# Latent attention with a mixture of experts on one core: queries made turned, by pairs of heads

### What is the reference?

```python
xn = _layernorm(x)
q = rmsnorm(xn @ q_a_w.T, q_a_ln_w) @ q_b_w.T          # 16 heads of 128 (nope) + 64 (rope)
c_kv, k_rope = split(xn @ kv_a_w.T)                    # 64 latent + 64 rope
kv = rmsnorm(c_kv, kv_a_ln_w) @ kv_b_w.T
q_rope = q_rope * cos + rotate_half(q_rope) * sin      # the same for k_rope
scores = (q_nope @ k_nope.T + q_rope @ k_rope.T) * SCALING, causal, softmax
out = attn @ v @ o_w.T
return x + out * silu(ffn(xn))                         # 8 experts, 256 -> 1024 -> 256, erf gelu
```

### Which lines change?

The operands of the query product are exchanged: 128 columns of the weights are stationary, and the 512 turned query latents of a sequence move. A product now holds 128 features of two heads by 512 tokens: one of rope features and one of nope features for each pair of heads, so there are as many products and columns as before, and no turning of queries. Rope is applied on partitions: ScalarE copies the rope product to `rope_rows`, four transfers on the SP queue write it to `rope_swap` with the halves of each head changed over, and GpSimd multiplies both by turned tables and adds them into `qt`, 64 partitions for each head. ScalarE copies the nope product into the other 64 partitions, and the high and low parts are then made from `qt` in SBUF. The second head of a pair has its rope features first, so the keys are kept in two orders, with one more transpose and wider copies for every tile of latents. The turned tables are made at the end of `front`, where the first two pairs' queries are also made; their rotations there pass from VectorE to GpSimd.

```diff
+ROPE_STEP, NOPE_STEP, LAG_ROTATE, LAG_ADD = -18, -10, 3, 1
+QUERY_H, QUERY_L = (-5, -5), (-4, -4)
...
+def swap_rope_rows(sp, keep, copied, n):
+    sp.wait_ge(*copied)
+    half = ROPE // 2
+    for first in range(0, P, ROPE):
+        for a, b in ((first, first + half), (first + half, first)):
+            sp.dma_start(keep["rope_swap"][a:a + half, n % 2, :], keep["rope_rows"][b:b + half, n % 2, :]) \
+                .then_inc(keep["s_swapped"][n % 2], 16)
+def rotate(engine, keep, n):
+    rows, swap = keep["rope_rows"][:, n % 2, :], keep["rope_swap"][:, n % 2, :]
+    engine.wait_ge(keep["s_swapped"][n % 2], 4 * 16 * (n // 2 + 1))
+    engine.tensor_tensor(rows, rows, keep["cos_turned"][:, :], ALU.mult)
+    engine.tensor_tensor(swap, swap, keep["sin_turned"][:, :], ALU.mult).then_inc(keep["s_query_products"], 1)
+def add_rotated(engine, keep, copied, n):
...
+    engine.tensor_tensor(qt[KV_LORA:, n % 2, 0, :], rows[KV_LORA:], swap[KV_LORA:], ALU.add)         .then_inc(keep["s_first_turned"], 1)
+    engine.wait_ge(keep["s_first_turned"], n + 1)
+    engine.tensor_tensor(qt[0:ROPE, n % 2, 1, :], rows[0:ROPE], swap[0:ROPE], ALU.add).then_inc(keep["s_queries_turned"], 1)
+    engine.wait_ge(keep["s_queries_turned"], n + 1)
+def query_hi(act, keep, n, hh):
+    act.wait_ge(keep["s_queries_turned"], n + 1)
+    act.copy(keep["qt_h"][:, n % 2, hh, :], keep["qt"][:, n % 2, hh, P:]).then_inc(keep["s_queries_hi_made"], 1)
+def query_lo(dve, keep, n, hh):
+    dve.wait_ge(keep["s_queries_hi_made"], 2 * n + hh + 1)
+    dve.tensor_tensor(keep["qt_l"][:, n % 2, hh, :], keep["qt"][:, n % 2, hh, P:], fp(keep["qt_h"][:, n % 2, hh, :]),
+                      ALU.subtract).then_inc(keep["s_queries_split"], 1)
...
+    pe.transpose(ps[:, 2 * P:3 * P], keep["keys"][:, t % 2, 0:HW], ident[:, :])
+    return pe.transpose(ps[:, 3 * P:4 * P], keep["keys"][:, t % 2, KV_LORA:], ident[:, :])
+def queries(pe, keep, ps, b, j, which):
+    cols = slice((2 * j + which) * P, (2 * j + which + 1) * P)
...
+    pairs = ((wq_h[:, 0, cols], qlt_h[:, 0, :]), (wq_l[:, 0, cols], qlt_h[:, 0, :]), (wq_h[:, 0, cols], qlt_l),
+             (wq_h[:, 1, cols], qlt_h[:, 1, :]), (wq_l[:, 1, cols], qlt_h[:, 1, :]))
+    for i, (w, a) in enumerate(pairs):
+        ins = pe.matmul(ps[:, :], w, a, start=(i == 0), stop=(i == len(pairs) - 1))
...
+def copy_rope(act, keep, ps, n):
+    return act.copy(keep["rope_rows"][:, n % 2, :], ps[:, :])
+def copy_nope(act, keep, ps, n):
+    act.copy(keep["qt"][0:KV_LORA, n % 2, 0, :], ps[0:KV_LORA, :])
+    return act.copy(keep["qt"][ROPE:, n % 2, 1, :], ps[ROPE:, :])
-def low_query_turns(dve, keep, ps, g, j):
-    return dve.tensor_tensor(keep["qt_l"][:, g % 2, j, :], ps[:, P:], fp(keep["qt_h"][:, g % 2, j, :]), ALU.subtract)
...
+        for j in range(PAIRS):
+            if b > 0 or j > 1:
+                first = UNITS * b + 2 * TILES * j
+                timed += [(max(first + ROPE_STEP, 0), ("rope", b, j)), (first + NOPE_STEP, ("nope", b, j))]
...
                     sp.dma_start_transpose(turned[:, h % 4, 0:SPAN, :], split[:, h % 2, 0, :]) \
                         .then_inc(s_hi_turned[h % 2], 16)
+                    if n % 2 == 0:
+                        swap(n // 2 + 3)
                     sp.wait_ge(s_lo, 4 + 2 * (n + 1))
...
+                    pe.wait_ge(keep["s_queries_split"], 2 * n + hh + 1)
```

More of the change, by code:

```diff
@@ L141, in build @@
         keep.update(
[L143 to L156, removed]
+            keyt_h=sb("keyt_h", [P, 2, 2, SEQ], FP32R),
+            keyt_l=sb("keyt_l", [P, 2, 2, SEQ], FP32R),
+            qlt_h=sb("qlt_h", [P, 2, 2, SEQ], FP32R),
+            qlt_l=sb("qlt_l", [P, 2, SEQ], FP32R),
+            keyt_f=sb("keyt_f", [P, 2, 2, P]),
+            cos_turned=sb("cos_turned", [P, SEQ]),
+            sin_turned=sb("sin_turned", [P, SEQ]),
+            rope_rows=sb("rope_rows", [P, 2, SEQ]),
+            rope_swap=sb("rope_swap", [P, 2, SEQ]),
+            qt_h=sb("qt_h", [P, 2, 2, SEQ - P], FP32R),
+            qt_l=sb("qt_l", [P, 2, 2, SEQ - P], FP32R),
+            qt=sb("qt", [P, 2, 2, SEQ]),
             raw=sb("raw", [P, 2, LATENT]),
             q_lat=sb("q_lat", [P, 2, 2 * P]),
[L160 removed]
+            keys=sb("keys", [P, 2, HW + KV_LORA]),
             values=sb("values", [P, 2, KV_LORA]),
             lat=sb("lat", [P, 2 * TILES, 2, KV_LORA], FP16),
[L163 removed]
             cos=sb("cos", [P, TILES, ROPE]),
             sin=sb("sin", [P, TILES, ROPE]),
[L167 removed]
+            turn=sb("turn", [P, 2, ROPE]),
         )
@@ L227, in normed @@
     engine.wait_ge(keep["s_latents_hi_made"], done + 1)
-    engine.tensor_scalar(keys[:, t % 2, 0:KV_LORA], raw[:, t % 2, Q_LORA:Q_LORA + KV_LORA], rms, None, ALU.mult)
+    for first in (0, HW):
+        engine.tensor_scalar(keys[:, t % 2, first:first + KV_LORA], raw[:, t % 2, Q_LORA:Q_LORA + KV_LORA], rms, None,
+                             ALU.mult)
     src = raw[:, t % 2, Q_LORA + KV_LORA:]
-    engine.tensor_tensor(turn[:, t % 2, 0, :], src, cos[:, t, :], ALU.mult)
-    engine.tensor_tensor(turn[:, t % 2, 1, :].rearrange("p (a f) -> p a f", a=2),
+    engine.wait_ge(keep["s_keys_normed"], done)
+    engine.tensor_tensor(turn[:, 0, :], src, cos[:, t, :], ALU.mult)
+    engine.tensor_tensor(turn[:, 1, :].rearrange("p (a f) -> p a f", a=2),
                          src.rearrange("p (a f) -> p a f", a=2)[:, ::-1, :],
@@ L234, in normed @@
     engine.wait_ge(keep["s_key_products"], done + 1)
-    engine.tensor_tensor(keys[:, t % 2, KV_LORA:], turn[:, t % 2, 0, :], turn[:, t % 2, 1, :],
+    engine.tensor_tensor(keys[:, t % 2, KV_LORA:HW], turn[:, 0, :], turn[:, 1, :],
                          ALU.add).then_inc(keep["s_keys_normed"], 1)
@@ L242, in normed @@
     engine.wait_ge(keep["s_latents_hi_made"], 1 + done + 1)
-    engine.tensor_tensor(lat[:, row, 1, :], scaled, lat[:, row, 0, :], ALU.subtract)
-def rotate(engine, keep, copied, done, g, t):
-    tok, q_turn = keep["q_tok"][:, g % 2, t, :, KV_LORA:], keep["q_turn"]
-    engine.wait_ge(*copied)
[L250 to L257, removed]
+    engine.tensor_tensor(lat[:, row, 1, :], scaled, lat[:, row, 0, :], ALU.subtract) \
+        .then_inc(keep["s_latents_split"], 1)
@@ new lines, in normed @@
+    engine.wait_ge(keep["s_latents_split"], done + 1)
+def swap_rope_rows(sp, keep, copied, n):
[10 more added lines that the diff above has]
+    engine.tensor_tensor(swap, swap, keep["sin_turned"][:, :], ALU.mult).then_inc(keep["s_query_products"], 1)
@@ new lines, in add_rotated @@
+def add_rotated(engine, keep, copied, n):
+    rows, swap, qt = keep["rope_rows"][:, n % 2, :], keep["rope_swap"][:, n % 2, :], keep["qt"]
+    engine.wait_ge(*copied)
+    engine.wait_ge(keep["s_query_products"], n + 1)
+    engine.tensor_tensor(qt[KV_LORA:, n % 2, 0, :], rows[KV_LORA:], swap[KV_LORA:], ALU.add)         .then_inc(keep["s_first_turned"], 1)
+    engine.wait_ge(keep["s_first_turned"], n + 1)
+    engine.tensor_tensor(qt[0:ROPE, n % 2, 1, :], rows[0:ROPE], swap[0:ROPE], ALU.add).then_inc(keep["s_queries_turned"], 1)
+    engine.wait_ge(keep["s_queries_turned"], n + 1)
@@ L277, in flips @@
     pe.transpose(ps[:, P:2 * P], q_lat[:, t % 2, P:], ident[:, :])
[L278 to L294, removed]
+    pe.transpose(ps[:, 2 * P:3 * P], keep["keys"][:, t % 2, 0:HW], ident[:, :])
+    return pe.transpose(ps[:, 3 * P:4 * P], keep["keys"][:, t % 2, KV_LORA:], ident[:, :])
+def queries(pe, keep, ps, b, j, which):
+    cols = slice((2 * j + which) * P, (2 * j + which + 1) * P)
+    wq_h, wq_l = keep["wq_h"], keep["wq_l"]
+    qlt_h, qlt_l = keep["qlt_h"][:, b % 2], keep["qlt_l"][:, b % 2, :]
+    pairs = ((wq_h[:, 0, cols], qlt_h[:, 0, :]), (wq_l[:, 0, cols], qlt_h[:, 0, :]), (wq_h[:, 0, cols], qlt_l),
+             (wq_h[:, 1, cols], qlt_h[:, 1, :]), (wq_l[:, 1, cols], qlt_h[:, 1, :]))
+    for i, (w, a) in enumerate(pairs):
+        ins = pe.matmul(ps[:, :], w, a, start=(i == 0), stop=(i == len(pairs) - 1))
     return ins
@@ L424, in front @@
     timed += [(s, ("latent", t)) for t, s in enumerate((44, 46, 48, 50))]
-    timed += [(51 + 2 * t + g, ("tile_queries", (g, t))) for g in range(2) for t in range(TILES)]
-    timed += [(60 + j, ("head_queries", j)) for j in range(GH)]
+    timed += [(54 + i, ("table", i)) for i in range(2)]
+    timed += [(s + j, (kind, j)) for j in range(2) for s, kind in ((56, "rope"), (58, "nope"))]
+    PARTS_AT = 61
+    ROTATE_AT = {59: 0, 61: 1}
     timed.sort(key=lambda job: job[0])
@@ L452, in front @@
     keep["first_latents"] = s_work, number["latent", TILES - 1] + 1
-    keep["first_queries"] = [left(number["head_queries", j]) for j in range(GH)]
+    keep["left"] = {w: left(max(n for n in range(len(jobs)) if home_of[n] == w)) for w in WORK}
     W1_SPLIT, W2_SPLIT = 4, FT - 2
@@ L567, in sync @@
                 load_pair(5)
+            if e == EXPERTS - 2:
+                sp.wait_ge(s_w1s, FT * (EXPERTS - 1))
+                for i, table in enumerate((cos_t, sin_t)):
```

(116 more changed lines are left out.)

41 lines of the change are left out of this document (17 added, 24 removed).

### Where does the old version spend its time?

How to read it: one execution, slowest core, us unless ns; L and a number is a source line. 1 busy time by engine, 2 the same in 40 slices (tenths; PEclk the granted TensorE clock), 3 DMA queues, 4 the chain that set the end, 5 groups by cost and what they waited for, 6 DMA issues and landing times.

```text
span 979.9 us, 26289 instructions
## 1 busy us (share of the span) xinstructions
PE 947.9 (97%) x9099; PEld 850.9 (87%) x9099; DVE 857.3 (87%) x2301; ACT 776.6 (79%) x2209; POOL 558.5 (57%) x760
## 2 busy tenths in 40 slices
PE   5999999999999999999999999999999999999987
PEld 4888888988898989898889888998989898889876
DVE  5979787686889998999998999899989989999996
ACT  3445455553999889998998898999989998999884
POOL 4324343720785488559746965796589459845500
PEclk9999999999999999999999999999999999999999
DMA  9586863500867858876897578667867886877784
GB/s 314 186 259 197 241 212 129 157 22 9 159 115 145 177 104 153 159 149 110 160 162 144 114 147 180 123 130 147 182 111 141 153 160 112 155 120 146 130 168 100
DMA packets 400531, 146.55 MB, mean 150 GB/s; under 512 B 342672, under 2 KB 394768, under 8 KB 400400
## 3 DMA queue, kind: packets, MB, share of 16 engines
q1 hardware_dynamic: 399488, 144.49, 69.3%
q10 hardware_dynamic: 912, 0.39, 0.1%
HBM read 45.48 MB, written 16.78 MB: 64 GB/s over the span
## 4 chain that ended last, share of the span: by engine, by line
PE 86%; DVE 8%; ACT 3%; issue 2%; DMA 1%; DVEq 0%; POOL 0%; SPq 0%; POOLq 0%
PE bank L262 23%; PE bank L288 14%; PE bank L1351 10%; PE bank L926 8%; PE bank L909 8%; PE bank L1331 8%; PE bank L294 5%; PE bank L1312 3%; DVE split L1241 2%; DVE probs L1209 2%; PE bank L1297 2%; ACT probs L1161 1%; PE bank L833 1%; DMA x_in<-in_L_attn_hidden_states 1%; PE bank L850 1%
## 5 line engine op out<-in xcount | busy, mean ns | idle before, releaser
L1161 ACT ACTIVATE probs<-probs,neg_max 128x128 f32<-128x128 f32 (+3 forms) x512 | 292.3, 571 | 24.6 <-DVE neg_max L1209 22.4
L1209 DVE CUSTOM_DVE_ANT_0 probs<-bank,mask 128x128 f32<-128x128 f32 (+3 forms) x512 | 248.6, 486 | 58.4 <-PE bank L262 50.0
L1241 DVE SCALAR_TENSOR_TENSOR split<-probs,split 128x768 f16<-128x768 f32 x252 | 248.8, 987 | 0.0
L251 POOL TENSOR_TENSOR q_turn<-q_tok,cos 128x256 f32<-128x256 f32 x120 | 110.8, 923 | 183.1 <-ACT q_tok L1141 179.6
L1170 ACT ACTIVATE split<-probs 128x768 f16<-128x768 f32 x252 | 187.3, 743 | 0.0
L262 PE MATMUL bank<-keyt_h,qt_h 128*128 128x256 f32 (+2 forms) x384 | 146.5, 381 | 12.0 <-DVE neg_max L1209 9.1
L1351 PE MATMUL bank<-lat,turned 128*128 128x64 f16 x3840 | 133.8, 193 | 0.5 <-issue 0.5
L711 ACT ACTIVATE gelu<-bank,b1t 128x512 f32<-128x512 f32 x64 | 44.3, 692 | 112.1 <-PE bank L909 109.8
L257 POOL TENSOR_TENSOR q_tok<-q_turn 128x256 f32<-128x256 f32 x120 | 126.6, 1055 | 9.4
L262 PE MATMUL bank<-keyt_h,qt_l 128*128 128x256 f32 (+2 forms) x384 | 129.4, 337 | 0.0
L262 PE MATMUL bank<-keyt_l,qt_h 128*128 128x256 f32 (+2 forms) x384 | 129.2, 337 | 0.0
(11 more groups left out here) (145 smaller groups left out, 2478.9 us busy)
## 6 DMA issues: line engine op xcount, KB each, us to landing
w_in<-in_L_ffn_w SPq DMA_DIRECT2D x16, 1024.0 KB, 6.3
xs<-xt_scratch SPq DMA_DIRECT2D x28, 256.0 KB, 3.3
x_in<-in_L_attn_hidden_states SPq DMA_DIRECT2D x8, 512.0 KB, 5.0
z_scratch<-z SPq DMA_DIRECT2D x16, 256.0 KB, 3.4
gate<-z_scratch SPq DMA_DIRECT2D x16, 256.0 KB, 3.2
aside<-in_L_attn_hidden_states SPq DMA_DIRECT2D x16, 256.0 KB, 3.3
out<-gate SPq DMA_DIRECT2D x16, 256.0 KB, 2.6
turned<-split SPq DMA_TRANSPOSE x252, 3.5
```

The lines of the kernel that those rows point to most:

```text
L251: engine.tensor_tensor(q_turn[:, 0], tok, keep["cos"][:, t, :].unsqueeze(1).to_broadcast([P, GH, ROPE]), ALU.mult)
L1161: act.activation(span, span, ACT.Exp, scale=-1.0, bias=neg_max[:, t:t + 1], accum_out=sums[:, h % 2, t:t + 1]).then_inc(s_probs, 1)
L1209: dve.tensor_tensor_reduce(out=probs[:, h % 2, home(t)], in0=score_bank[s % 2][:, 0:N], in1=mask[:, SEQ - N:SEQ], scale=-SCALE, scalar=-NE ...
L1241: dve.scalar_tensor_tensor(split[:, h % 2, 1, cols], probs[:, h % 2, cols], P_SCALE, split[:, h % 2, 0, cols], ALU.mult, ALU.subtract).the ...
```

### What were the times without the change?

| what | before |
| --- | --- |
| median of three runs | 982.32 us |
| profiled execution, its time | 981.66 us |
| its span | 979.9 us |
| PE busy, share of the span | 947.9 us, 97% |
| PE weight loads busy | 850.9 us, 87% |
| DVE busy | 857.3 us, 87% |
| ACT busy | 776.6 us, 79% |
| POOL busy | 558.5 us, 57% |
| DMA queue q1, share of 16 engines | 69.3% |
| chain that ended last: PE, DVE, ACT | 86%, 8%, 3% |
| of it the query products (L288) | 14% |
| of it the turning of queries (L294) | 5% |

### What was expected?

TensorE was taken to bound attention (59.40 of 60 us), VectorE and ScalarE close behind. A stretch falling to 57.8 to 58 saves some 28 us over about 730, the seam costs 2: 956 us, range 936 to 974.

### Faster or slower?

Change in run time: +14.8%.

The changed kernel takes 1128.35 us (median of 4 runs, 1122.34 to 1134.14) where the kernel before takes 982.42: a ratio of 1.1483, 95% interval 1.1422 to 1.1545, or 146 us slower.

The account below looks back on a forecast made before the run.

Parts of the forecast that it names:

- took off 52: Attention part, TensorE: four transposes fewer for each of 128 heads, 56 us, less about 4 us given back: 52 us.
- 1390 ns a head: ScalarE in attention: three 512-column copies and two casts a pair, 2779 ns, 1390 a head against 1365 before: the same.
- The seam of the two parts: Where the kernel's two parts meet: the longer chain of copy, transfer, rotation and split may cost 2 us.
- floor of 56.3 us in a stretch of 60: Attention part: with TensorE relieved, VectorE's work of about 56.3 us sets the least time of a stretch, 59.4 before.
- 57.8 to 58: Pace expected for a 60 us stretch of attention, above the floor; over about 730 us some 28 us less.
- off the path: GpSimd's four operations a pair, at 1290 ns each, 5.2 us a pair, were claimed not to set the time.
- 500 to 650 ns: VectorE's low part of the queries, read from SBUF only beside a busy GpSimd; 552 ns from PSUM before.
- the 7 or so of the sum: VectorE's added work in attention: about 56.3 us in a stretch of 60 where it had 55.72.
- keep their number and width: Query products on TensorE: claimed unchanged in number and width, so nothing was added or taken off for them.
- The way to slower that was named: SP queue: four transfers a pair delay transposes, TensorE waits over half a microsecond a head, about 1000 us; slower: 0.12.

### Why was the prediction wrong?

The prediction was 956 us, faster; 1128.35 us was measured, 146 us slower than before. The main cause is the new schedule: with two constants of it changed, so that the rotation stands behind the latents' root and the two products of a pair in different steps, the kernel took 1036.66 us, 91.7 us less. GpSimd's work beside VectorE's operations in SBUF is most of the rest.

**What held.** The transposes went: TensorE has 472 instructions fewer. Its busy time, 947.9 us before, is 913.7 us in a run with the three causes below taken away: 34 us less, where the prediction took off 52; no run removed the transposes alone. ScalarE's work was put at 1390 ns a head; the three copies of a pair took 587, 582 and 577 ns and a cast 502, so it is (587 + 582 + 577) / 2 + 502 = 1375. The seam of the two parts was put at 2 us; the first score product came 2.1 us later.

**The step that failed first** is the one from a floor of 56.3 us in a stretch of 60, "which three coupled engines will not reach: I take 57.8 to 58", with GpSimd's four operations a pair "off the path". What was 60 us of work took 72 (862 us in the place of 718). The step went from busy sums to a pace without laying the new chain against the schedule steps that it has, and GpSimd was on the path: 11% of the chain that ended last, 0% before. From the copy of the rope product to VectorE's use of the root of the next sequence's latents there are five steps, 7.1 us at 718 us for 508 steps. The chain with four issues, the landing, two multiplications and the root took 9.7 us (611.4 to 621.1 us). The root stands behind the rotation in GpSimd's list, so VectorE waited 41.4 us in all, and with VectorE everything. With the rotation put behind the root and nothing else changed, the kernel took 1076.85 us, 51.5 less.

**The second** is a size. VectorE's low part of the queries (what is left of them when the high part is taken off), read from SBUF beside GpSimd, was put at 500 to 650 ns, from one row of another operation; it took 936 ns in the mean, 1297 in the median. VectorE had 74 us more to do, not the 7 or so of the sum (0.6 us in 60): 48 us in this operation and 19 in the low part of the probabilities, which the prediction left as it was. With GpSimd's operations cut from 512 columns to 16 it went back to 553 ns. Once the rotation stood behind the root and the products apart, the full GpSimd work was worth 50.1 us (1036.66 against 986.60).

The Trainium skill, "SBUF — State Buffer", section "Who interferes with whom", says that a VectorE instruction with two SBUF inputs contends with a GpSimd instruction that reads SBUF, and that one with at most one SBUF input, outside the two-port modes, does not. The traces agree: 550 to 558 ns with one operand in PSUM, 552 to 1319 ns in the changed kernel (400 to 1080 us) with both in SBUF. The page also calls the shared ports "an exclusive lock". The traces bear that out: all 50 low parts that start while GpSimd works on two tensors end 0.41 to 0.43 us after that operation, whatever its length, where one alone takes 0.55; they wait for nearly the whole rest of it.

The trace of the kernel before showed this already. The prediction read the 768-column low part of the probabilities, 977 ns, which seldom met GpSimd there; the 512-column one, fewer columns, took 1015, and 652 at the shortest:

```profile
L1241 DVE SCALAR_TENSOR_TENSOR split<-probs,split 128x512 f16<-128x512 f32 x99 | 100.5, 1015 | 0.0
```

```profile
578.70 0.73 POOL L252 TENSOR_TENSOR q_turn<-q_tok,sin 128x256 f32<-128x256 f32 x1
578.76 1.22 DVE L1241 SCALAR_TENSOR_TENSOR split<-probs,split 128x512 f16<-128x512 f32 x1
```

**The third** was not in the prediction at all: that the query products "keep their number and width" says nothing of where they stand. Before, one product of five matmuls came every four steps; after, ten in one step of eight, with three copies behind them. With the rope product made three steps earlier VectorE's wait for score products fell from 52.2 to 0.4 us (290 to 1000 us) and the kernel by 40.2 us.

**Together** these three, rotation ahead of the root (51.5 us), both products of a pair in one step (40.2 us) and GpSimd beside VectorE's SBUF operations (50.1 us), are 141.8 of the 146 us. The first share depends on the order in which they are taken away: with GpSimd cut to 16 columns first the kernel fell by 93.6 us, because the chain became shorter too. The third share holds more than the change added, since the kernel before had GpSimd work beside VectorE as well. TensorE's clock added to the loss: behind two waits of 0.75 and 2.48 us ten query products took 3.88 us at a granted clock of 0.56, between its two levels of 1.2 and 2.4 GHz, where they take 2.33 us at 1.00. In the mean the clock was 0.961 in the changed kernel and 0.996 with the two constants of the schedule changed. So a TensorE with fewer instructions was busy for longer (960.7 us).

**The way to slower that was named**, the transfers between the transposes on the SP queue, was not it: in the changed kernel TensorE waits 1.5 us before the mixing products, which need the transposes, and 1.5 us more that are put down to a transpose. It appears when the three causes are gone, with 27.0 us before the mixing products, and is one reason why even then the kernel takes 986.60 us and the 52 us of transposes are not won. The other is ScalarE, 56.25 us of 60, and VectorE's 53.56: the room under the old pace was small. How the two share it stays open.

Two slips in the sums play no part in the miss: 57.8 to 58 us in the place of 60, over 730 us, is 24 to 27 us less, not 28; and half a microsecond more than saved for each of 128 heads is 64 us, so the way to slower would have ended above 1040 us, not at 1000.

### What carries over to other kernels?

When a stage of work is rearranged in a kernel with a fixed order on every engine, count the steps from each new producer to its consumer and lay the new chain's durations against them, and look at what else stands behind each wait in the same queue. Keep the work of a step even: the sum over eight steps can be the same while one of them starves the next engine. Moving an operand from PSUM to SBUF is not neutral for VectorE when GpSimd works beside it; take its time from a row with both engines on SBUF, and look at the shortest and the longest beside the mean.

### What did the runs show of the hardware?

- VectorE's 384-column subtraction of two SBUF tiles took 552 ns at the shortest. When it started while GpSimd worked on two tensors, it waited until that operation was nearly done: it ended 0.42 us after it, in all 50 cases of the changed kernel (400 to 1080 us) and, within 0.02 us, in all 88 of the kernel before with both operands in SBUF (400 to 940 us). With one operand in PSUM it took 552 ns beside the same operations.
- It goes the other way too: GpSimd's 512-column operations took 1440 to 1780 ns in the mean and 1265 to 1283 at the shortest.
- GpSimd's adds on 64 partitions took as long as its multiplications on 128: at the shortest 1272 and 1283 ns (L284, L286) against 1265 and 1270 (L274, L275).
- One issue of a 64 KB transfer held the SP queue for 0.5 to 0.6 us in one place of the changed kernel, four of them 2.4 us there and 3.8 us in a run with the three causes taken away, longer than the 2.0 and 2.3 us that these transfers took in the median from issue to landing.
